# Cross attention on one core: ctx loaded a second time with keys on partitions, instead of turned on TensorE

## The chip, the core and the metric

The kernel runs on one core of one Trainium2 chip. Its inputs and output lie in HBM. The metric is the device time of one execution in microseconds, the median of several runs; lower is better.

Five engines work side by side and wait for each other by semaphores: PE (TensorE, matmuls; its weight loads are shown apart as PEld), DVE (VectorE), ACT (ScalarE), POOL (GpSimd) and SP (SyncE), which here only issues DMAs.

## The reference

`x` is 64 batches of 512 rows of 512 values, `ctx_1024` is 64 batches of 77 keys of 512 values, both float32. In each batch every row of x attends to the 77 keys, and the attended value is added to the row:

```python
scores = jnp.einsum('brd,bfd->brf', H_real, H_fake)
weights = jax.nn.softmax(scores, axis=-1)
context = jnp.einsum('brf,bfd->brd', weights, H_fake)
return H_real + context
```

with `H_real` = x and `H_fake` = ctx_1024. ctx is used twice: as the keys of the scores, where the 512 values have to lie on partitions, and as the values of the context, where the 77 keys have to.

## The kernel before

P is 128. A batch of x is held as `x_sb[s]`, transposed by the host so that the 512 values of a row are C = 4 chunks of 128 partitions, with T = 4 tiles of 128 rows; ctx is held the same way as `ctxT_sb[s]` (128 partitions x 4 chunks x 77 keys). Both have UNROLL = 10 slots. The result of a batch is added into its own `x_sb[s]` and stored from there.

One *step* t does one batch's work in a software pipeline over three batches. PE makes the scores of batch t (`score`, 16 float32 matmuls, which the trace shows as 32 instructions), turns the probabilities of batch t-1 so that keys are on partitions (`turn_probs`, four transposes into `pT_ps`), and multiplies them with ctx for batch t-2 (`attend`, eight float32r matmuls into the four PSUM banks `context`). In `turn_ctx` PE also turns ctx of batch t-1 into the PSUM bank `ctx_ps`, ahead of the scores.

The precision of `attend` comes from splitting each operand into a high part, rounded to float32r, and the low part that is left. With 77 keys there is room on the 128 partitions for some of the cross terms, so that two matmuls a chunk do. The operands are stacked for that: `ctx[s][0]` and `ctx[s][1]` are the two stacks of ctx, `pT[s][0]` and `pT[s][1]` those of the probabilities. Some keys stand in a stack twice: keys 64 to 76 again behind key 76, and keys 0 to 31 again on partitions 96 to 127.

The engines' shares of a step:

- ACT: `high_ctx` (L315, two copies out of `ctx_ps`), `high_probs` (L315, one copy out of `pT_ps`), `exponentiate` (L343, four exps with their row sums), `complete_probs` (L315, one copy).
- DVE: `low_ctx` (L377), `find_max` (L403), `add` chunk 0 (L372), `low_probs0` (L377), `add` chunk 1, `low_probs1` (L377), `invert_sum` (L411), `add` chunks 2 and 3.
- POOL: `normalise` (L218, three forms) of batch t, then `arrange_ctx` (L201 to L203) of batch t+1, which lays the keys out in `ctx_cols` as they have to stand in the stacks, for PE to turn.
- SP: the store of batch t-2 when its four chunks are added (L173), then, once the store of batch t-3 is complete, the load of ctxT and x of batch t+7 into the slot that it leaves (L152, L154). Before the first step SP issues the loads of ten batches.

All DMAs are issued by SP, in this order, in one queue. The order on each engine is written out by hand; the first three steps (PEEL) and the last one stand outside a loop of six rounds of ten steps. `Batch(i, t)` gives the batch's index, its slot (mod 10) and its parity (mod 2), by which the double buffers are chosen. `ctx_ps` and `pT_ps` are one PSUM bank each; the two `scores` banks and four `context` banks make up the eight.

Of the kernel before, what the change touches and what calls it, by code (L numbers as in the profile page):

```python
# [46 lines left out]
WARM = 12  # L47
# [12 lines left out]


def cross_attention(nc, xT, ctxT, outT):
# [4 lines left out]
    assert 0 < Z and 2 * Z <= Q and R == C * P  # L67
    assert UNROLL % 2 == 0 and 2 < AHEAD and C * R * 4 <= 4 * 2048
# [6 lines left out]
    with ExitStack() as stack:  # L75
# [10 lines left out]
        ctxT_sb = [sbuf(f"ctxT_sb{s}", [P, C, K]) for s in range(UNROLL)]  # L86
        identity = sbuf("identity", [P, P])
# [18 lines left out]
        ctx_loaded = [semaphore(f"ctx_loaded{s}") for s in range(UNROLL)]  # L106
        first_loaded = [None] + [semaphore(f"first_loaded{t}") for t in range(1, T)]
# [42 lines left out]
        def _(sp):  # L150
            def load(b):
                sp.dma_start(ctxT_sb[b.slot][:], ctxT[b.index]).then_inc(ctx_loaded[b.slot], DMA)  # L152
                if b.offset > 0:
                    sp.dma_start(x_sb[b.slot][:], xT[b.index]).then_inc(x_loaded[b.slot], DMA)  # L154
                    return

                for t in range(T):
                    sp.dma_start(x_sb[0][:, t], xT[0, :, t]).then_inc(first_loaded[t] if t else x_loaded[0], DMA)  # L158
# [7 lines left out]
            def step(i, t):  # L166
# [7 lines left out]
                if UNROLL <= t + AHEAD < B:  # L174
# [16 lines left out]
        def _(pool):  # L191
# [40 lines left out]
            pool.wait_ge(ctx_loaded[0], DMA)  # L232
            arrange_ctx(Batch(0, 0))
            steps(pool, step, end=B - 1)
            wait_for_sums(Batch(0, B - 1))
            normalise(Batch(0, B - 1))

        @block.tensor
        def _(pe):
# [7 lines left out]
            pe.wait_ge(pads_zeroed, 6)  # L247
# [15 lines left out]
            def turn_ctx(b):  # L263
                pe.wait_ge(ctx_cols_ready, b.index + 1)
                if b.offset >= 1:

                    pe.wait_ge(ctx_low_ready, b.index)
                for c in range(C):
                    last = nc.tensor.transpose(ctx_ps[:, c * P:(c + 1) * P], ctx_cols[b.parity][:, c, :],  # L269
                                               identity[:])  # L270
                last.then_inc(ctx_turned, 1)

            def turn_probs(b):
                pe.wait_ge(probs_ready, b.index + 1)
                if b.offset >= 1:

                    pe.wait_ge(probs_stacked, b.index)
# [195 lines left out]
```

## Time and profile before

| | |
|---|---|
| median of 3 runs | 419.04 us (418.54 to 419.04) |
| the profiled execution's own time | 418.99 us |
| its span | 417.2 us |
| busy: PE, PEld, DVE, ACT, POOL | 405.4, 378.5, 345.1, 224.9, 134.4 us |
| HBM read, written | 77.20 MB, 67.11 MB |
| granted clock of PE | 0.997 of full |

The span is what the profile sees of the program; what lies around it is 418.99 - 417.2 = 1.8 us. Busy shares are averages over the whole span; what stands on the path is told by the chain of waits and by the timeline of one step. A row of the timeline says: start, duration, engine, line, operation, output<-inputs, count of instructions, and in brackets how long the engine was idle before it and what ended that. A matmul row's duration includes the time in which its last results drain, so that it overlaps the next row.

### The profile page before, as it was taken

Reading aid. Unit: us, or ns where it says so; the run is one execution under the profiler, and the core shown is the slowest. Engines: PE = TensorE matmul, PEld = TensorE weight load, DVE = VectorE, ACT = ScalarE, POOL = GpSimd, SP = SyncE. Lnnn points to the kernel's source line nnn. Section 1 sums busy time; section 2 is a strip of 40 time slices with the busy share of each in tenths; the row PEclk is TensorE's granted clock in tenths of the full one; section 3 lists DMA queues with packets and bytes.
Section 4 is the critical chain, followed back from the end, with each engine's and each line's share of the span. In section 5 each row is a group of like instructions: output and inputs, shape, how many; then the busy total and the mean of one; then the engine's idle time right before and its main releaser. Section 6 shows DMA issues by size and latency. Waiting matters only on the chain.

```text
span 417.2 us, 9946 instructions
## 1 busy us (share of the span) xinstructions
PE 405.4 (97%) x3084; PEld 378.5 (91%) x3084; DVE 345.1 (83%) x583; ACT 224.9 (54%) x769; POOL 134.4 (32%) x390
## 2 busy tenths in 40 slices
PE   8999999999999999999999999999999999999992
PEld 7999999999999999999999999999999999999971
DVE  2488888888888888888888888888888888888885
ACT  1655555555655655655655655655655645645651
POOL 1432432432432432432432432342342332342330
PEclk9999999999999999999999999999999999999998
DMA  7999999999999999999999999999999999964438
GB/s 262 420 410 340 384 422 421 379 375 341 389 350 348 385 361 340 387 349 354 382 357 342 382 355 348 378 357 348 376 357 356 369 367 351 374 245 185 201 126 277
DMA packets 32027, 144.45 MB, mean 346 GB/s; under 512 B 3216, under 2 KB 15504, under 8 KB 16016
## 3 DMA queue, kind: packets, MB, share of 16 engines
q1 hardware_dynamic: 32016, 144.32, 93.6%
q8 instruction: 5, 0.08, 0.1%
q14 instruction: 6, 0.05, 0.0%
HBM read 77.20 MB, written 67.11 MB: 346 GB/s over the span
## 4 chain that ended last, share of the span: by engine, by line
PE 94%; DMA 2%; DVE 1%; SPq 1%; issue 0%; ACT 0%; DVEq 0%
PE scores L259 53%; PE context L292 28%; PE pT_ps L279 7%; PE ctx_ps L269 6%; DMA x_sb<-xT 2%; DVE x_sb L372 1%; DVE pT L377 1%; SPq L158 0%; ACT pT L315 0%; SPq L152 0%; DVEq L75 0%; DVE inv_sum L411 0%
## 5 line engine op out<-in xcount | busy, mean ns | idle before, releaser
L259 PE MATMUL scores<-ctxT_sb,x_sb 128*128 128x77 f32 x2048 | 236.5, 274 | 1.0 <-DMA x_sb<-xT 1.0
L259 PEld LDWEIGHTS scores<-ctxT_sb,x_sb 128*128 128x128 f32 x2048 | 233.8, 192 | 1.3 <-issue 1.2
L372 DVE TENSOR_TENSOR x_sb<-context,x_sb 128x512 f32<-128x512 f32 x256 | 170.6, 689 | 29.6 <-PE context L292 25.5
L315 ACT ACTIVATE pT<-pT_ps 128x512 fp32r<-128x512 f32 (+1 forms) x128 | 76.3, 596 | 174.6 <-DVE pT L377 95.6
L218 POOL TENSOR_TENSOR probs<-exps,inv_sum 128x308 f32<-128x308 f32 (+2 forms) x192 | 83.0, 461 | 267.6 <-DVE inv_sum L411 267.6
L292 PE MATMUL context<-pT,ctx 128*128 128x512 f32 x512 | 133.5, 403 | 3.7 <-DVE x_sb L372 3.7
L292 PEld LDWEIGHTS context<-pT,ctx 128*128 128x128 f32 x512 | 91.2, 189 | 20.7 <-issue 4.1
L377 DVE TENSOR_TENSOR pT<-pT_ps,pT 64x512 fp32r<-64x512 f32 (+1 forms) x128 | 88.4, 691 | 5.1 <-ACT pT L315 1.2
L343 ACT ACTIVATE exps<-scores,neg_max 128x77 f32<-128x77 f32 x256 | 79.4, 331 | 8.4 <-DVE neg_max L403 8.4
L315 ACT ACTIVATE ctx<-ctx_ps 128x512 fp32r<-128x512 f32 (+1 forms) x128 | 75.0, 586 | 0.7
L377 DVE TENSOR_TENSOR ctx<-ctx_ps,ctx 77x512 fp32r<-77x512 f32 x64 | 43.9, 686 | 19.3 <-ACT ctx L315 19.3
L343 ACT ACTIVATION_READ_ACCUMULATOR exps<-scores,neg_max 128x1 f32 x256 | 54.7, 214 | 0.0
L269 PEld LDWEIGHTS ctx_ps<-identity,ctx_cols 128*128 128x128 f32 x256 | 31.5, 140 | 8.1
L279 PE MATMUL pT_ps<-identity,probs 128*128 128x128 f32 x256 | 38.5, 273 | 0.0
L269 PE MATMUL ctx_ps<-identity,ctx_cols 128*128 128x128 f32 x256 | 38.2, 271 | 0.0
L403 DVE TENSOR_REDUCE neg_max<-scores 128x4 f32<-128x308 f32 x64 | 30.6, 479 | 8.7 <-PE scores L259 8.4
L279 PEld LDWEIGHTS pT_ps<-identity,probs 128*128 128x128 f32 x256 | 30.1, 151 | 0.1
L201 POOL COPY ctx_cols<-ctxT_sb 128x308 f32<-128x308 f32 x64 | 28.5, 445 | 1.6 <-DMA ctxT_sb<-ctxT 1.6
L203 POOL COPY ctx_cols<-ctxT_sb 128x128 f32<-128x128 f32 x64 | 18.9, 296 | 0.0
L202 POOL COPY ctx_cols<-ctxT_sb 128x52 f32<-128x52 f32 x64 | 14.6, 229 | 0.0
L411 DVE RECIPROCAL inv_sum<-row_sum 128x4 f32<-128x4 f32 x64 | 11.4, 178 | 3.4 <-ACT exps L343 1.4
L243 PE MATMUL context<-ones 128*128 128x512 f32 x12 | 4.9, 580 | 1.5 <-DVE ones L363 1.5
(12 smaller groups left out, 7.5 us busy)
## 6 DMA issues: line engine op xcount, KB each, us to landing
x_sb<-xT SPq DMA_DIRECT2D x63, 1024.0 KB, 6.6
outT<-x_sb SPq DMA_DIRECT2D x62, 1024.0 KB, 4.7
ctxT_sb<-ctxT SPq DMA_DIRECT2D x64, 154.0 KB, 4.6
outT<-x_sb SPq DMA_DIRECT2D x8, 256.0 KB, 3.5
x_sb<-xT SPq DMA_DIRECT2D x4, 256.0 KB, 4.9
```

The lines of the kernel that those rows point to most:

```text
L201: nc.gpsimd.tensor_copy(cols[:, :, 0:K], source[:])
L203: nc.gpsimd.tensor_copy(cols[:, :, 3 * Q:P], source[:, :, 0:Q]).then_inc(ctx_cols_ready, 1)
L218: last = nc.gpsimd.tensor_tensor(probs[b.parity][:, :, cols], source, scale.to_broadcast(list(source.shape)), ALU.mult)
L259: last = nc.tensor.matmul(tiles(scores[b.parity])[:, t, :], x_sb[b.slot][:, t, c, :], ctxT_sb[b.slot][:, c, :], start=(c == 0), stop=(c == ...
L269: last = nc.tensor.transpose(ctx_ps[:, c * P:(c + 1) * P], ctx_cols[b.parity][:, c, :], identity[:])
L279: last = nc.tensor.transpose(pT_ps[:, t * P:(t + 1) * P], probs[b.parity][:, t, :], identity[:])
L292: last = nc.tensor.matmul(context[c][:], ctx[b.parity][n][:, c * P:(c + 1) * P], pT[b.parity][n][:], start=(n == 0), stop=(n == 1))
L315: return nc.scalar.activation(out, in_, ACT.Copy)
L343: last = nc.scalar.activation(exps[s][:, r, :], tiles(scores[s])[:, r, :], ACT.Exp, bias=neg_max[s][:, r:r + 1], accum_out=row_sum[s][:, r ...
L372: nc.vector.tensor_tensor(x, context[c][:].rearrange("p (t r) -> p t r", t=T), x, ALU.add).then_inc(chunk_added, 1)
L377: return nc.vector.tensor_tensor(out, value, high.bitcast(F32), ALU.subtract)
L403: nc.vector.tensor_reduce(neg_max[b.parity][:], tiles(scores[b.parity]), AX.X, ALU.max, negate=True).then_inc(neg_max_ready, 1)
```

## The change

- `ctx` comes from HBM a second time: `ctxN`, made by the host, has the keys on partitions, 96 rows of 512 values a batch (77 keys, keys 64 to 76 again, six rows of zeros). It has ten slots `ctxN_sb` of its own. SP issues its load (`load_rows`) behind the next batch's loads at the start, and behind the same batch's x later.
- `turn_ctx`, `ctx_ps`, `ctx_cols` and `arrange_ctx` are gone. The PSUM bank that is left makes `pT_ps` double.
- The stacks of ctx are made from `ctxN_sb`: the high parts on ACT, now three copies of batch t in step t, behind `high_probs` of batch t-1; the low part on POOL, behind `normalise`. They have five buffers (`STACKS`).
- The order on DVE and ACT in a step changes; 10 warm matmuls instead of 12; the zeros of five stacks are written at the start.

```diff
+STACKS = 5
+        self.stack = offset % STACKS
+        ctxN_sb = [sbuf(f"ctxN_sb{s}", [S, C * P]) for s in range(UNROLL)]
-        ctx_cols = [sbuf(f"ctx_cols{s}", [P, C, P]) for s in range(2)]
-        ctx = [[sbuf(f"ctx{s}_{n}", [P, C * P], F32R) for n in range(2)] for s in range(2)]
+        ctx = [[sbuf(f"ctx{s}_{n}", [P, C * P], F32R) for n in range(2)] for s in range(STACKS)]
-        pT_ps = psum("pT_ps", [P, 512])
-        ctx_ps = psum("ctx_ps", [P, 512])
+        pT_ps = [psum(f"pT_ps{s}", [P, 512]) for s in range(2)]
...
+            def load_rows(b):
+                sp.dma_start(ctxN_sb[b.slot][:], ctxN[b.index]).then_inc(rows_loaded[b.slot], DMA)
...
                     load(b)
+                    load_rows(b)
 
             for t in range(UNROLL):
                 load(Batch(0, t))
+                if t >= 1:
+                    load_rows(Batch(0, t - 1))
+            load_rows(Batch(0, UNROLL - 1))
...
+            def low_ctx(b):
+
+                stack0, stack1 = ctx[b.stack]
+                pool.wait_ge(ctx_high_ready, b.index + 1)
+                nc.gpsimd.tensor_tensor(stack1[0:K, :], ctxN_sb[b.slot][0:K, :], stack0[0:K, :].bitcast(F32),
+                                        ALU.subtract).then_inc(ctx_low_ready, 1)
+
             def step(i, t):
-                b = Batch(i, t + 1)
-                pool.wait_ge(ctx_loaded[b.slot], b.round * DMA + DMA)
-                if t >= 1:
-                    pool.wait_ge(ctx_turned, b.index - 1)
                 wait_for_sums(Batch(i, t))
                 normalise(Batch(i, t))
-                arrange_ctx(b)
+                low_ctx(Batch(i, t))
...
             def turn_probs(b):
                 pe.wait_ge(probs_ready, b.index + 1)
-                if b.offset >= 1:
-
-                    pe.wait_ge(probs_stacked, b.index)
+                if b.offset >= 2:
+
+                    pe.wait_ge(probs_stacked, b.index - 1)
...
             def step(i, t):
-                if t >= 1:
-                    turn_ctx(Batch(i, t - 1))
                 score(Batch(i, t))
                 if t >= 1:
                     turn_probs(Batch(i, t - 1))
...
             def high_ctx(b):
-                stack0, stack1 = ctx[b.parity]
-                act.wait_ge(ctx_turned, b.index + 1)
-                if b.offset >= 2:
-
-                    act.wait_ge(context_ready, b.index * C - C)
-                copy(stack0[:], ctx_ps[:])
-                copy(stack1[3 * Q:P, :], ctx_ps[Q:2 * Q, :]).then_inc(ctx_high_ready, 1)
+                stack0, stack1 = ctx[b.stack]
+                rows = ctxN_sb[b.slot]
+                act.wait_ge(rows_loaded[b.slot], b.round * DMA + DMA)
+
+
+                copy(stack0[0:S, :], rows[:])
+                copy(stack0[3 * Q:P, :], rows[0:Q, :])
+                copy(stack1[3 * Q:P, :], rows[Q:2 * Q, :]).then_inc(ctx_high_ready, 1)
...
             def step(i, t):
-                if t >= 1:
-                    high_ctx(Batch(i, t - 1))
-                    high_probs(Batch(i, t - 1))
                 exponentiate(Batch(i, t))
                 if t >= 1:
+                    high_probs(Batch(i, t - 1))
+                high_ctx(Batch(i, t))
+                if t >= 1:
                     complete_probs(Batch(i, t - 1))
...
             def step(i, t):
-                if t >= 1:
-                    low_ctx(Batch(i, t - 1))
                 find_max(Batch(i, t))
-
                 if t >= 2:
                     add(Batch(i, t - 2), 0)
-                if t >= 1:
-                    low_probs0(Batch(i, t - 1))
+                invert_sum(Batch(i, t))
                 if t >= 2:
                     add(Batch(i, t - 2), 1)
                 if t >= 1:
+                    low_probs0(Batch(i, t - 1))
                     low_probs1(Batch(i, t - 1))
-                invert_sum(Batch(i, t))
                 if t >= 2:
                     for c in range(2, C):
                         add(Batch(i, t - 2), c)
...
+    order = np.concatenate([np.arange(K), np.arange(2 * Q, K)])
+    ctxN = np.zeros((B, 3 * Q, D), np.float32)
+    ctxN[:, :len(order)] = np.asarray(ctx_1024)[:, order]
```

On PE, in a step of the loop, before the change, from the end of one step's attend (context) to the start of the next one's:

```order
L292 MATMUL context<-pT_1,ctx_1 128x512
L264 REGISTER_ALU
L269 MATMUL ctx_ps<-identity,ctx_cols 128x128 x4
L259 MATMUL scores<-ctxT_sb,x_sb 128x77 x16
L279 MATMUL pT_ps<-identity,probs 128x128 x4
L290 ISA
L292 MATMUL context<-pT_0,ctx_0 128x512
```

And the same place after the change:

```order
L280 MATMUL context<-pT_1,ctx_1 128x512
L257 MATMUL scores<-ctxT_sb,x_sb 128x77 x16
L262 REGISTER_ALU
L267 MATMUL pT_ps<-identity,probs 128x128 x4
L278 ISA
L280 MATMUL context<-pT_0,ctx_0 128x512
```

The scores now follow the previous step's attend directly; the four transposes of ctx are gone, and nothing else has moved on PE.

On ACT, one step of the loop before the change, from the exps of batch t to those of the next (L315 is the copy helper):

```order
L343 ACTIVATE exps,row_sum<-scores,neg_max 128x77 x4
L315 ACTIVATE pT_0<-pT_ps 77x512
L322 ISA
L315 ACTIVATE ctx_0<-ctx_ps 128x512
L315 ACTIVATE ctx_1<-ctx_ps 32x512
L315 ACTIVATE pT_1<-pT_ps 128x512
L337 REGISTER_ALU
L343 ACTIVATE exps,row_sum<-scores,neg_max 128x77 x4
```

And after it (the copy helper is L300):

```order
L329 ACTIVATE exps,row_sum<-scores,neg_max 128x77 x4
L300 ACTIVATE pT_1<-pT_ps 128x512
L300 ACTIVATE ctx_0<-ctxN_sb 96x512
L300 ACTIVATE ctx_0<-ctxN_sb 32x512
L300 ACTIVATE ctx_1<-ctxN_sb 32x512
L300 ACTIVATE pT_0<-pT_ps 77x512
L323 REGISTER_ALU
L329 ACTIVATE exps,row_sum<-scores,neg_max 128x77 x4
```

The exps now come ahead of `high_probs` (pT_1), three copies of ctx stand between `high_probs` and `complete_probs` (pT_0), and the scores' maximum is followed by the exps at once.

## Rows read from the trace of the kernel before

**Rows 1.** The page: busy time by engine, and the chain that ended last, by line
```profile
PE 405.4 (97%) x3084; PEld 378.5 (91%) x3084; DVE 345.1 (83%) x583; ACT 224.9 (54%) x769; POOL 134.4 (32%) x390
...
PE scores L259 53%; PE context L292 28%; PE pT_ps L279 7%; PE ctx_ps L269 6%; DMA x_sb<-xT 2%; DVE x_sb L372 1%; DVE pT L377 1%; SPq L158 0%; ACT pT L315 0%; SPq L152 0%; DVEq L75 0%; DVE inv_sum L411 0%
```

**Rows 2.** The timeline of PE in one step: start us, us, engine, line, tiles, count
```profile
202.58 0.60 PE L269 MATMUL ctx_ps<-identity,ctx_cols 128*128 128x128 f32 x4
203.01 3.69 PE L259 MATMUL scores<-ctxT_sb,x_sb 128*128 128x77 f32 x32
206.54 0.60 PE L279 MATMUL pT_ps<-identity,probs 128*128 128x128 f32 x4
206.90 2.08 PE L292 MATMUL context<-pT,ctx 128*128 128x512 f32 x8
208.82 0.60 PE L269 MATMUL ctx_ps<-identity,ctx_cols 128*128 128x128 f32 x4
```

**Rows 3.** Busy time by windows; the last three numbers are clock, DMA share, GB/s
```profile
10.00:30.00 20.00, 19.04 (x155) 18.05 (x154) 12.90 (x24) 11.64 (x44) 6.43 (x19) 1.00 1.02 415
35.00:45.00 10.00, 10.00 (x83) 9.57 (x83) 8.74 (x16) 5.22 (x16) 4.18 (x12) 1.00 0.88 302
45.00:75.00 30.00, 30.00 (x232) 28.14 (x231) 25.74 (x43) 17.39 (x60) 9.84 (x28) 1.00 1.02 417
100.00:350.00 250.00, 250.00 (x1926) 234.79 (x1926) 215.52 (x361) 139.66 (x480) 83.90 (x243) 1.00 1.00 362
```

**Rows 4.** DMA issues from 45 to 75 us: count, KB each, us to landing
```profile
x_sb<-xT SPq DMA_DIRECT2D x5, 1024.0 KB, 7.9
...
ctxT_sb<-ctxT SPq DMA_DIRECT2D x5, 154.0 KB, 5.7
```

**Rows 5.** The timeline of DVE at the start: first maximum and first reciprocal
```profile
9.89 0.48 DVE L403 TENSOR_REDUCE neg_max<-scores 128x4 f32<-128x308 f32 x1 [6.94 <-PE scores L259]
11.77 0.18 DVE L411 RECIPROCAL inv_sum<-row_sum 128x4 f32<-128x4 f32 x1 [1.40 <-ACT exps L343]
```

**Rows 6.** The timeline of DVE in one step
```profile
203.58 0.69 DVE L377 TENSOR_TENSOR pT<-pT_ps,pT 32x512 fp32r<-32x512 f32 x1
204.30 0.18 DVE L411 RECIPROCAL inv_sum<-row_sum 128x4 f32<-128x4 f32 x1
204.51 1.29 DVE L372 TENSOR_TENSOR x_sb<-context,x_sb 128x512 f32<-128x512 f32 x2
```

**Rows 7.** Groups by line and form: busy us, mean ns, idle before
```profile
L218 POOL TENSOR_TENSOR probs<-exps,inv_sum 128x308 f32<-128x308 f32 x64 | 45.0, 703 | 267.6 <-DVE inv_sum L411 267.6
...
L315 ACT ACTIVATE ctx<-ctx_ps 32x512 fp32r<-32x512 f32 x64 | 37.6, 587 | 0.7
...
L218 POOL TENSOR_TENSOR probs<-exps,inv_sum 128x128 f32<-128x128 f32 x64 | 25.8, 403 | 0.0
```

**Rows 8.** The timeline of PE at the start: first stages
```profile
11.24 3.77 PE L259 MATMUL scores<-ctxT_sb,x_sb 128*128 128x77 f32 x32 [0.96 <-DMA x_sb<-xT]
...
19.68 2.10 PE L292 MATMUL context<-pT,ctx 128*128 128x512 f32 x8
...
22.05 3.69 PE L259 MATMUL scores<-ctxT_sb,x_sb 128*128 128x77 f32 x32
```

**Rows 9.** The timeline of the end, from the last scores on
```profile
396.45 3.69 PE L259 MATMUL scores<-ctxT_sb,x_sb 128*128 128x77 f32 x32
...
403.74 2.43 PE L292 MATMUL context<-pT,ctx 128*128 128x512 f32 x8 [0.89 <-DVE x_sb L372]
...
406.01 0.60 PE L279 MATMUL pT_ps<-identity,probs 128*128 128x128 f32 x4
...
408.72 3.92 DVE L372 TENSOR_TENSOR x_sb<-context,x_sb 128x512 f32<-128x512 f32 x6
```

**Rows 10.** The timeline of SP, issues at the start: first stores, first reload
```profile
24.84 6.78 SPq L173 DMA_DIRECT2D outT<-x_sb  x2
37.70 0.36 SPq L152 DMA_DIRECT2D ctxT_sb<-ctxT  x1
```

More of the change, by code:

```diff
@@ L46 @@
 DMA = 16
-WARM = 12
+WARM = 10
+STACKS = 5
 class Batch:
@@ L66, in cross_attention @@
     Z = K - 2 * Q
-    assert 0 < Z and 2 * Z <= Q and R == C * P
-    assert UNROLL % 2 == 0 and 2 < AHEAD and C * R * 4 <= 4 * 2048
+    S = ctxN.shape[1]
+    assert 0 < Z and 2 * Z <= Q and R == C * P and S == 3 * Q
+    assert UNROLL % 2 == 0 and UNROLL % STACKS == 0 and 2 < AHEAD and C * R * 4 <= 4 * 2048
     PEEL = (B - 1) % UNROLL
@@ L106, in cross_attention @@
         ctx_loaded = [semaphore(f"ctx_loaded{s}") for s in range(UNROLL)]
+        rows_loaded = [semaphore(f"rows_loaded{s}") for s in range(UNROLL)]
         first_loaded = [None] + [semaphore(f"first_loaded{t}") for t in range(1, T)]
@@ L154, in load @@
                     sp.dma_start(x_sb[b.slot][:], xT[b.index]).then_inc(x_loaded[b.slot], DMA)
-                    return
-                for t in range(T):
-                    sp.dma_start(x_sb[0][:, t], xT[0, :, t]).then_inc(first_loaded[t] if t else x_loaded[0], DMA)
+                else:
+                    for t in range(T):
+                        sp.dma_start(x_sb[0][:, t], xT[0, :, t]).then_inc(first_loaded[t] if t else x_loaded[0], DMA)
+            def load_rows(b):
+                sp.dma_start(ctxN_sb[b.slot][:], ctxN[b.index]).then_inc(rows_loaded[b.slot], DMA)
             def store_by_chunk(b):
@@ L220, in normalise @@
                 last.then_inc(probs_ready, 1)
+            def low_ctx(b):
[3 more added lines that the diff above has]
+                                        ALU.subtract).then_inc(ctx_low_ready, 1)
             def step(i, t):
-                b = Batch(i, t + 1)
-                pool.wait_ge(ctx_loaded[b.slot], b.round * DMA + DMA)
-                if t >= 1:
-                    pool.wait_ge(ctx_turned, b.index - 1)
                 wait_for_sums(Batch(i, t))
                 normalise(Batch(i, t))
-                arrange_ctx(b)
[L232 to L236, printed above, removed]
+                low_ctx(Batch(i, t))
+            steps(pool, step, end=B)
         @block.tensor
@@ L261, in score @@
                 last.then_inc(scores_ready, 1)
-            def turn_ctx(b):
-                pe.wait_ge(ctx_cols_ready, b.index + 1)
-                if b.offset >= 1:
[L267 to L271, printed above, removed]
             def turn_probs(b):
                 pe.wait_ge(probs_ready, b.index + 1)
-                if b.offset >= 1:
-                    pe.wait_ge(probs_stacked, b.index)
+                if b.offset >= 2:
+                    pe.wait_ge(probs_stacked, b.index - 1)
                 for t in range(T):
-                    last = nc.tensor.transpose(pT_ps[:, t * P:(t + 1) * P], probs[b.parity][:, t, :],
+                    last = nc.tensor.transpose(pT_ps[b.parity][:, t * P:(t + 1) * P], probs[b.parity][:, t, :],
                                                identity[:])
@@ L291, in attend @@
                     for n in range(2):
-                        last = nc.tensor.matmul(context[c][:], ctx[b.parity][n][:, c * P:(c + 1) * P],
+                        last = nc.tensor.matmul(context[c][:], ctx[b.stack][n][:, c * P:(c + 1) * P],
                                                 pT[b.parity][n][:], start=(n == 0), stop=(n == 1))
@@ L305, in _ @@
             steps(pe, step, end=B)
-            turn_ctx(Batch(0, B - 1))
             attend(Batch(0, B - 2))
@@ L355, in _ @@
             steps(act, step, end=B)
-            high_ctx(Batch(0, B - 1))
             high_probs(Batch(0, B - 1))
@@ L363, in _ @@
             nc.vector.memset(ones[:].bitcast(F32), 1.0).then_inc(ones_ready, 1)
-            for s in range(2):
-                for tile in (probs[s][:, :, K + Z:3 * Q], ctx_cols[s][:, :, K + Z:3 * Q], ctx[s][1][2 * Q:3 * Q, :].bitcast(F32)):
-                    nc.vector.memset(tile, 0.0).then_inc(pads_zeroed, 1)
+            for tile in [probs[s][:, :, K + Z:3 * Q] for s in range(2)] + [
+                    ctx[s][1][2 * Q:3 * Q, :].bitcast(F32) for s in range(STACKS)]:
+                nc.vector.memset(tile, 0.0).then_inc(pads_zeroed, 1)
             def add(b, c):
@@ L377, in low @@
                 return nc.vector.tensor_tensor(out, value, high.bitcast(F32), ALU.subtract)
-            def low_ctx(b):
-                stack0, stack1 = ctx[b.parity]
-                if b.offset >= 2:
-                    dve.wait_ge(context_ready, b.index * C - C)
-                dve.wait_ge(ctx_high_ready, b.index + 1)
-                low(stack1[0:K, :], ctx_ps[0:K, :], stack0[0:K, :]).then_inc(ctx_low_ready, 1)
             def low_probs0(b):
@@ L429, in step @@
                         add(Batch(i, t - 2), c)
-            steps(dve, step, end=B - 1)
-            low_ctx(Batch(0, B - 2))
-            find_max(Batch(0, B - 1))
-            low_probs0(Batch(0, B - 2))
-            low_probs1(Batch(0, B - 2))
-            invert_sum(Batch(0, B - 1))
-            for c in range(C):
-                add(Batch(0, B - 3), c)
-            low_ctx(Batch(0, B - 1))
+            steps(dve, step, end=B)
             for c in range(2):
```

26 lines of the change are left out of this document (10 added, 16 removed).

## The prediction

> **What bounds the kernel now.** I read the page first: PE is busy 97% of the span, and of the chain that ended last four PE lines hold nearly everything, scores 53%, context 28%, pT_ps 7%, ctx_ps 6% [rows 1]. So a microsecond taken from PE's stream should be a microsecond of the kernel, unless something close behind takes over. The second view is the timeline of PE in one step [rows 2]: ctx_ps starts at 202.58, scores at 203.01, pT_ps at 206.54, context at 206.90 and the next ctx_ps at 208.82. A step is 6.24 us, without a gap. Its parts by starts are 0.43 + 3.53 + 0.36 + 1.92.
>
> The third view is the busy time by windows with the DMA's rate [rows 3], because the change adds bytes. From 100 to 350 us the queue moves 362 GB/s. That is demand: 1024 KB of x in, as many out, and 154 KB of ctxT [rows 4] are 2.255 MB a step, and 2.255 / 6.24 is 361. Its DMA share is 1.00 there, which looks like a full queue, but the same column reads 1.02 at 415 GB/s (10 to 30 us, loads alone) and 1.02 at 417 (45 to 75 us, loads and stores, while the queue makes up what it lost at the start). I take the rate, not the share: 417 is the measured capacity for this mixture, with some 15% to spare now.
>
> **The change, part by part.** *Turning ctx on PE goes.* 64 groups of four transposes are removed. In a steady step the scores would start where ctx_ps starts now: 0.43 us by the timeline's starts. The four instructions' 0.60 us includes the drain that lies under the next group, so I don't take it. Since 3.53 + 0.36 + 1.92 is 5.81, the rest of the step is unchanged. Bounds: 0.36 (the price of the other group of four) and 0.60. I take 0.43.
>
> *Does the new order keep PE fed?* One step, counted from the start of its scores. The scores end at 3.69 [rows 2], so find_max starts at 3.73. The first step, which has nothing else in its way, shows 1.88 from the maximum to the reciprocal (9.89 to 11.77) [rows 5]; now exps again follow the maximum directly, so the reciprocal is at 5.61. Behind it DVE has an add (0.21 after it, 204.30 to 204.51), then two subtractions and an add with 0.72 between starts (203.58 to 204.30), then two adds in 1.29 [rows 6]: 5.82, 6.54, 7.26, 7.98, and the end at 9.27. The next find_max can start at 9.54. DVE's serial chain is thus 5.54 of 5.81: covered, by 0.27 only. ctx's subtraction is no longer in it.
>
> ACT: exps until 5.5, high_probs to 6.1, then three ctx copies. No row shows ACT reading SBUF; the nearest is its 32x512 copy from PSUM, 587 ns [rows 7]. I take 0.59 each, so high_ctx ends at 7.9 and complete_probs (which needs DVE's second subtraction, 7.95) at 8.55. attend(t-1) asks for it at 9.71. Cover 1.2 us: the copies could cost up to 0.95 each without PE waiting. Lower end: nothing, they are hidden.
>
> POOL: three copies (under 1 us) go, one 77x512 subtraction comes. Its 128x308 form takes 703 ns and the 128x128 form 403 [rows 7], a slope of 1.67 ns an element, so 512 elements are 0.703 + 204 x 1.67 = 1.04 us. It starts behind high_ctx at 7.9 and is queued ahead of the next normalise at 11.6. Even at twice the price it ends by 10.0. What attends to it is two steps later. POOL is busy 32% of the span now [rows 1]. None of this enters the sum.
>
> *The start.* Scores of batch 1 start at 11.24 after waiting 0.96 for x [rows 8]. The rows of batch 0 are queued behind x of batch 1, so that stays, and two warm matmuls fewer, other memsets and the first ctx_ps change nothing ahead of it. Then attend(0), at 19.68 now, must wait for a longer ACT list: scores end 15.01, maximum and exps (1.88 less the last hand-over) until 16.8, then high_probs, three copies and complete_probs at 0.59 each, 19.8. It starts 0.25 later, and without ctx_ps the scores of batch 3 start at 22.05 + 0.25 - 0.43, that is 21.87: 0.2 gained (0 to 0.9).
>
> *The 60 steps* from there to the last scores [rows 8, 9]: (396.45 - 22.05) / 60 is 6.24 without exception. At 5.81 they are 25.8 shorter.
>
> *The end.* Now attend(62) starts 7.29 after the last scores' start (403.74 - 396.45) [rows 9]. After, it waits for complete_probs at 8.55, because high_ctx(63) stands ahead of it on ACT and two adds ahead of the subtractions on DVE. It then runs unstalled (1.92 to pT_ps, where it took 406.01 - 403.74 = 2.27), so pT_ps, the subtractions and the last six adds come 8.6 + 1.92 - 9.56 = 0.96 later, where 9.56 is 406.01 - 396.45.
>
> Sum: -0.2 - 25.8 + 1.0 = -25.0. The profiled execution took 418.99 (span 417.2), so it becomes 394.0; the median of 419.04 is the same to 0.05. I forecast 394.0.
>
> *The second load, the disputed term.* 96 x 2048 bytes are 0.1966 MB a step, 12.6 MB in all. Demand becomes 2.4515 MB / 5.81 = 422 GB/s against a capacity of 417: the queue needs 5.41 + 0.47 = 5.88 us a step. It costs time only once its lead is used up. The lead: x of batch t+7 is issued after step t's last add (9.3 after its scores start, as above, plus 1.1 for store and ctxT) and lands 7.9 later in a backlog [rows 4]; it is needed 7 x 5.81 = 40.7 after. That leaves 22.4. Used at the start: the first reload went out at 37.70 [rows 10], held by the first store, which stood behind ten preloaded batches. Ten rows transfers put it 10 x 0.1966 / 0.417 = 4.7 later, at 42.4, where step 3 alone would allow 21.87 + 9.3 + 0.5 = 31.7: 10.7 behind. The weak stretch from 35 to 45 us (302 GB/s, [rows 3]) costs 120 / 417 x 10 = 2.9 more. So 13.6. Then 53 steps x 0.07 add 3.7: 17.3 of 22.4. It holds, with 5 us to spare. After the last load only 1.05 MB a step remain (2.5 us in 5.81), and the backlog is gone before the last stores.
>
> The price of a rows transfer is between 0.46 (by bytes at the best full rate) and 0.63: x takes 1.0486 / 0.417 = 2.51 us for 8192 bytes on each of 128 partitions, and 2048 bytes are a quarter of that if 96 partitions don't go faster than 128. I take 0.47, the row nearest being the ctxT loads that are part of the 417.
>
> The Trainium skill, "SBUF — State Buffer", section Door 1: The DMA port swizzle, says that partitions 0 to 63 all lie behind the eight even ports, so that a transfer to 96 partitions loads eight ports with 8 partitions each and eight with 4. By its 27.2 GB/s a port a rows transfer would be 0.131 MB / 218 GB/s = 0.60 us, an estimate from that page, close to the upper end above. No row of before shows a 96-partition transfer.
>
> **The rivals.**
> *The lead runs out.* At 0.63 the queue's pace is 6.04: 13.6 + 53 x 0.23 = 25.8, 3.4 over the lead, and PE waits for x in the last ten steps: 397.4. At the 302 GB/s of the weak stretch a rows transfer is 0.65: 398.4. A lead 3 us shorter on top gives 401. For it: only 5 us to spare, and the start's backlog is my own sum. Against: 30 us at 417. It decides from a pace of 5.81 + 8.8 / 53 = 5.98, or 410 GB/s.
>
> *DVE's chain sets the step.* If hand-overs cost 0.1 a step more than its 0.27 of cover, the step is 5.91 and the kernel 6 later: 400. For: 5.54 of 5.81. Against: each price is from a row.
>
> *The queue is full already.* If 362 GB/s at share 1.00 is the ceiling, a step needs 6.77: 13.6 + 53 x 0.96 = 64.5, 42 over the lead: 436, slower than before. One mechanism, at SP's reload, and it makes the kernel slower from 5.81 + (25.0 + 8.8) / 53 = 6.45 us a step, below 380 GB/s. Against it stands the row of 417 for 30 us of the same mixture.
>
> The Trainium skill, "HBM Reference", section Specifications, gives a core about 358 GB/s of its stack's bandwidth, which is this rival: 2.4515 / 0.358 is 6.85 us a step, some 440 us. The same page's section Access says that a core streaming alone measures about 425; by rows 3 this case agrees with that, not with 358.
>
> *It doesn't do what it says:* a PE step bound by something under the transposes, so that their 0.43 is filled by waiting: 418 to 420. PE's rows leave no gap for it.
>
> **How the numbers follow.** The forecast 0.66, the lead 0.18, DVE's chain 0.08, the full queue 0.05, no effect 0.03. The range runs from 390.5 (a gain of 0.49 a step) to 402, which takes in both middle rivals. This kernel can't tell less than 0.2% (0.8 us) from no change: faster 0.92, within 0.03, slower 0.05.
>
> **What would show it.** PE's scores start on each other at 5.81, with no idle ahead of scores L257; 4 transposes a step, not 8. DVE's last add of a step ends 0.2 to 0.3 before the next find_max. ACT's copies near 590 ns, POOL's subtraction near 1.04 us. A DMA rate of 415 to 422 from 50 to 340 us, x landing 8 to 10 us after issue. I am wrong if PE waits for x_sb late in the run, or if the windows settle below 410 GB/s.

## The result: slower, 429.6 us, and the profile after

The changed kernel takes 429.56 us (median of 4 runs, 426.23 to 431.97), the one before 418.79 in the same comparison: a ratio of 1.0247, interval 1.0213 to 1.028. The forecast was 394.0 in 390.5 to 402. The profiled execution took 430.55 (span 428.7).

The page after, its busy line and the chain that ended last, answer to [rows 1]:

```profile
PE 397.1 (93%) x2826; PEld 363.8 (85%) x2826; DVE 299.4 (70%) x520; ACT 268.4 (63%) x833; POOL 164.9 (38%) x262
...
DMA outT<-x_sb 44%; PE scores L257 23%; PE context L280 11%; DMA x_sb<-xT 4%; PE pT_ps L267 3%; SPq L161 2%; SPq L152 2%; SPq L154 2%; DVE x_sb L357 0%; SPq L158 0%; ACT exps L329 0%; SPq L176 0%; DVE pT L362 0%; SPq L175 0%; DVEq L78 0%
```

PE was nearly the whole chain before; now it is under two fifths of it, and stores hold 44%: SP may reload a slot only when its store is complete. The transposes of ctx are gone from PE, yet its busy time fell by 8 us only, where 27.5 were to go: some of what is left ran at half clock, and a group of matmuls with a gap behind it is counted with its drain (3.77 us for 3.53 to the next start).

Two more views tell the same. The first two lines say what SP waited for before the change, the third after it (us in total, times, longest); the last two are the issues of the stores, before and after, with the time to landing:

```profile
SPq L173 <- DVE x_sb L372: 249.9, 61, 7.5
SPq L152 <- DMA outT<-x_sb: 16.0, 7, 5.8
...
SPq L152 <- DMA outT<-x_sb: 231.8, 54, 10.2
...
outT<-x_sb SPq DMA_DIRECT2D x62, 1024.0 KB, 4.7
...
outT<-x_sb SPq DMA_DIRECT2D x62, 1024.0 KB, 11.2
```

Before, SP waited for DVE to finish a batch; after, it waits in all 54 reloads for a store to land. Two stores are under way at a time, so two steps take one landing and the issues behind it: stores of the chain start at 235.45 and 248.74, 13.3 us apart.

In the middle of the run, before x is short, PE's timeline (start, duration, engine, line) answers to [rows 2]:

```profile
162.93 3.69 PE L257 MATMUL scores<-ctxT_sb,x_sb 128*128 128x77 f32 x32
166.46 0.60 PE L267 MATMUL pT_ps<-identity,probs 128*128 128x128 f32 x4
166.81 2.07 PE L280 MATMUL context<-pT,ctx 128*128 128x512 f32 x8
168.72 3.47 PE L257 MATMUL scores<-ctxT_sb,x_sb 128*128 128x77 f32 x30
```

A step is 5.79 us with no gap, as forecast (5.81). From about 200 us on it looks otherwise; here is the chain of waits after, in order of time (start, duration, what):

```profile
248.74 11.21 DMA outT<-x_sb
...
260.64 9.48 DMA x_sb<-xT
270.12 0.23 issue
270.35 3.79 PE scores L257 x32
```

A store takes 11.2 us, then the load of x of the same slot 9.5, then the scores that waited for it start. The timeline of SP after, its first stores and first reload, and two loads of x with 29 others between them:

```profile
32.39 7.19 SPq L176 DMA_DIRECT2D outT<-x_sb  x2
50.05 0.36 SPq L152 DMA_DIRECT2D ctxT_sb<-ctxT  x1
...
104.79 0.33 SPq L154 DMA_DIRECT2D x_sb<-xT  x1
...
300.91 0.33 SPq L154 DMA_DIRECT2D x_sb<-xT  x1
```

The reload that the forecast put at 42.4 goes out at 50.05 ([rows 10] had 37.70). Over the 30 steps between the two loads of x the queue's pace is (300.91 - 104.79) / 30 = 6.54 us, where I had 5.88; over all 53 steps, from the first reload to the last at 393.01, it is 6.47. The windows after (busy time of PE, PEld, DVE, ACT, POOL; then clock, DMA share, GB/s), against [rows 3]:

```profile
10.00:30.00 20.00, 18.32 (x84) 17.78 (x84) 4.53 (x10) 10.31 (x36) 6.13 (x11) 0.57 1.04 327
...
75.00:175.00 100.00, 100.00 (x759) 94.32 (x758) 79.93 (x139) 72.41 (x229) 44.02 (x69) 1.00 1.01 385
200.00:300.00 100.00, 91.15 (x667) 81.34 (x666) 70.51 (x122) 62.92 (x196) 39.57 (x61) 1.00 1.01 371
```

From 10 to 30 us the queue does nothing but preload. Before it moved 415 GB/s there, now 327, although the only new thing in it is the 96-partition transfer of the rows. The DMA share is above 1 in both: it tells nothing of the rate. The other surprise is the clock, 0.57 in that window, the lower of PE's two levels for most of it (1.2 of 2.4 GHz). PE's start after, against [rows 8]:

```profile
11.68 7.04 PE L257 MATMUL scores<-ctxT_sb,x_sb 128*128 128x77 f32 x32 [2.42 <-DMA x_sb<-xT]
18.51 1.06 PE L267 MATMUL pT_ps<-identity,probs 128*128 128x128 f32 x4
19.37 6.94 PE L257 MATMUL scores<-ctxT_sb,x_sb 128*128 128x77 f32 x32
...
29.67 3.69 PE L257 MATMUL scores<-ctxT_sb,x_sb 128*128 128x77 f32 x32
```

PE waited 2.42 us for x of batch 1 (0.96 before), and the next 32 matmuls took 7.04 us where they took 3.77. The scores of batch 3 start at 29.67, not at 21.87. The Trainium skill, "TensorE: Matmul & The Clock Gate", Part 1, says that PE's default state is the throttled one and that sustained activity releases it; the rows agree that the lower level follows a wait, with 11.24 in [rows 8] as the case of a shorter one that it did not follow.

### The profile page after: what moved, and what is told of

It reads as the page before. It is cut to its first block, busy times and chain, and to the rows that moved or that the text cites. A ratio compares the mean times of both kernels' runs of the same rounds, so it can differ in the third digit from the quotient of the medians.

```text
span 428.7 us, 9174 instructions
## 1 busy us (share of the span) xinstructions
PE 397.1 (93%) x2826; PEld 363.8 (85%) x2826; DVE 299.4 (70%) x520; ACT 268.4 (63%) x833; POOL 164.9 (38%) x262
## 4 chain that ended last, share of the span: by engine, by line
DMA 48%; PE 37%; SPq 7%; issue 6%; DVE 1%; ACT 0%; DVEq 0%; ACTq 0%
DMA outT<-x_sb 44%; PE scores L257 23%; PE context L280 11%; DMA x_sb<-xT 4%; PE pT_ps L267 3%; SPq L161 2%; SPq L152 2%; SPq L154 2%; DVE x_sb L357 0%; SPq L158 0%; ACT exps L329 0%; SPq L176 0%; DVE pT L362 0%; SPq L175 0%; DVEq L78 0%
## 5 line engine op out<-in xcount | busy, mean ns | idle before, releaser
L257 PEld LDWEIGHTS scores<-ctxT_sb,x_sb 128*128 128x128 f32 x2048 | 244.1, 197 | 31.9 <-issue 28.3
L257 PE MATMUL scores<-ctxT_sb,x_sb 128*128 128x77 f32 x2048 | 246.5, 280 | 17.8 <-issue 13.9
L280 PE MATMUL context<-pT,ctx 128*128 128x512 f32 x512 | 138.3, 414 | 5.4 <-issue 5.4
L300 ACT ACTIVATE ctx<-ctxN_sb 32x512 fp32r<-32x512 f32 (+1 forms) x192 | 120.8, 629 | 2.7 <-DMA ctxN_sb<-ctxN 1.2
L280 PEld LDWEIGHTS context<-pT,ctx 128*128 128x128 f32 x512 | 95.3, 196 | 23.4 <-issue 6.0
L226 POOL TENSOR_TENSOR ctx<-ctxN_sb,ctx 77x512 fp32r<-77x512 f32 x64 | 81.4, 1272 | 48.5 <-ACT ctx L300 48.5
L300 ACT ACTIVATE pT<-pT_ps 128x512 fp32r<-128x512 f32 (+1 forms) x128 | 76.9, 601 | 9.0 <-PE pT_ps L267 4.0
L329 ACT ACTIVATION_READ_ACCUMULATOR exps<-scores,neg_max 128x1 f32 x256 | 52.0, 203 | 0.0
L267 PE MATMUL pT_ps<-identity,probs 128*128 128x128 f32 x256 | 39.8, 279 | 0.0
L241 PEld LDWEIGHTS context<-ones 128*128 128x128 f32 x10 | 3.0, 312 | 2.2 <-DVE ones L348 1.5
L351 DVE MEMSET ctx<- 32x512 f32 x5 | 2.4, 485 | 0.4 <-issue 0.2
## 6 DMA issues: line engine op xcount, KB each, us to landing
outT<-x_sb SPq DMA_DIRECT2D x62, 1024.0 KB, 11.2
```

Of the source, the lines that this page charges most:

```text
L226: nc.gpsimd.tensor_tensor(stack1[0:K, :], ctxN_sb[b.slot][0:K, :], stack0[0:K, :].bitcast(F32), ALU.subtract).then_inc(ctx_low_ready, 1)
L257: last = nc.tensor.matmul(tiles(scores[b.parity])[:, t, :], x_sb[b.slot][:, t, c, :], ctxT_sb[b.slot][:, c, :], start=(c == 0), stop=(c == ...
L267: last = nc.tensor.transpose(pT_ps[b.parity][:, t * P:(t + 1) * P], probs[b.parity][:, t, :], identity[:])
L280: last = nc.tensor.matmul(context[c][:], ctx[b.stack][n][:, c * P:(c + 1) * P], pT[b.parity][n][:], start=(n == 0), stop=(n == 1))
L300: return nc.scalar.activation(out, in_, ACT.Copy)
L329: last = nc.scalar.activation(exps[s][:, r, :], tiles(scores[s])[:, r, :], ACT.Exp, bias=neg_max[s][:, r:r + 1], accum_out=row_sum[s][:, r ...
```

## The experiments

Each kernel ran beside the kernel before on the same chip. I use one number throughout: what a rows transfer costs in the preloads. It is (MB of a batch's loads / rate from 10 to 30 us) less 1.2063 / 0.415 = 2.91 us of ctxT and x alone. For the changed kernel: 1.4029 / 0.327 = 4.29, so 1.38 us. The forecast had 0.47. For the later stretch, of loads and stores mixed, I compare the time from one reload to the next, as the mean from the first reload to the last.

### The second load taken away after the first ten batches

```diff
-                    load_rows(b)
...
-                act.wait_ge(rows_loaded[b.slot], b.round * DMA + DMA)
+                act.wait_ge(rows_loaded[b.slot], DMA)
```

> The changed kernel with ctxN loaded only for the first ten batches; later batches make their ctx stacks from those stale rows, so the context is wrong after batch 9, and the work of every engine is the same. It takes 54 of 64 rows transfers (10.6 MB) away and nothing else. If the second load is what made the change slower, by whatever mechanism, PE's step is 5.79 to 5.81 to the end and no wait for x is left: 54 x 0.44 are gained on before, against a start that loses about 8 us (scores of batch 3 at 29.7 in the changed kernel, 22.05 before) and an end 1 later: 418.8 - 26.4 + 7.6 + 1 = 401, and 393 to 395 if the start recovers. If instead the new order of ACT, DVE and POOL is at fault, it stays above 418.

402.05 us (ratio 0.9571, 0.9501 to 0.964), against the 401 that the sum with the slow start gives. PE is busy 96% of the span and its waits for x after the start are gone. So the reorganised work of ACT, DVE and POOL is not at fault; the second load costs some 28 us, and the start, still at clock 0.57, about 8.

This run also shows what the queue does without rows in it:

```profile
75.00:175.00 100.00, 100.00 (x757) 94.26 (x756) 79.71 (x139) 72.71 (x230) 43.75 (x69) 1.00 1.01 375
200.00:300.00 100.00, 100.00 (x764) 94.51 (x764) 80.07 (x139) 71.88 (x223) 44.97 (x69) 1.00 1.01 388
...
outT<-x_sb SPq DMA_DIRECT2D x62, 1024.0 KB, 10.2
```

A store takes 10.2 us to land, so the queue is backed up here too, and yet it moves 375 and 388 GB/s, not 417; 412 only from 300 to 350 us. Its reloads go out from 51.59 to 358.14, 5.78 us a step, where the forecast had 5.41 for these transfers. PE never waits, since the lead suffices.

### The rows padded to 128 partitions

```diff
-        ctxN_sb = [sbuf(f"ctxN_sb{s}", [S, C * P]) for s in range(UNROLL)]
+        ctxN_sb = [sbuf(f"ctxN_sb{s}", [P, C * P]) for s in range(UNROLL)]
...
-    ctxN = np.zeros((B, 3 * Q, D), np.float32)
+    ctxN = np.zeros((B, P, D), np.float32)
```

> The changed kernel with ctxN padded to 128 partitions (128 x 2048 bytes, a third more bytes in the rows transfer); ACT and POOL read the same 96 and 77 rows. Theory of the shape: 96 partitions are spread over the 16 DMA engines six each, so that an engine writes partitions other than those that its x and ctxT packets go to, and engines get in each other's way; with 128 partitions that is gone, ten preloads run at 415 GB/s as before (not 327), the mixture near 417, a step needs 2.517 / 0.417 = 6.04, total 400 to 408, faster than before. Theory of bytes and packets: 2 KB packets are dear whatever their partitions (1.1 to 1.4 us for 96 of them by the changed kernel's first 30 us), so 128 cost a third more: 436 to 445.

412.97 us (0.9833, 0.9765 to 0.99; faster than before, though the interval does not exclude a gain under 2%): a third more bytes in the transfer, and 17 us less than the changed kernel. Its windows:

```profile
10.00:30.00 20.00, 18.81 (x151) 17.95 (x151) 11.12 (x22) 15.61 (x50) 9.58 (x16) 1.00 1.03 412
75.00:175.00 100.00, 100.00 (x764) 94.51 (x763) 80.19 (x139) 71.97 (x223) 44.54 (x69) 1.00 1.02 416
200.00:300.00 100.00, 94.67 (x700) 85.65 (x699) 73.39 (x128) 66.22 (x206) 41.06 (x64) 1.00 1.01 388
```

The preloads run at 412 GB/s again, which makes this transfer 1.468 / 0.412 - 2.91 = 0.66 us for 262 KB, against 1.38 for 197 KB. The theory of bytes is out. The time was above the 400 to 408 expected, because the rate falls from 416 to 388 later; see the end.

### The same bytes on 128 partitions

```diff
-                sp.dma_start(ctxN_sb[b.slot][:], ctxN[b.index]).then_inc(rows_loaded[b.slot], DMA)
+                sp.dma_start(ctxN_sb[b.slot][:, 0:3 * P], ctxN[b.index]).then_inc(rows_loaded[b.slot], DMA)
...
-    ctxN = np.zeros((B, 3 * Q, D), np.float32)
+    ctxN = np.zeros((B, P, 3 * P), np.float32)
```

> The changed kernel with the rows transfer as 128 partitions x 1536 bytes: exactly the bytes of the changed kernel's, in 128 packets instead of 96; the last 128 values of each row are zeros in place of ctx, so the last chunk of the context is wrong. Shape: 2.4515 / 0.417 = 5.88 a step, 394 to 404. Bytes: as the changed kernel, 425 to 432. Packet count: above it, 435 or more.

403.93 us (0.9621, 0.9536 to 0.9707). Not a byte less than the changed kernel, 32 packets more a batch, and 26 us faster. The transfer costs 1.4029 / 0.412 - 2.91 = 0.50 us. The one thing that differs in the queue is how the bytes are spread over partitions. Of the 26 us, 6.6 are the first reload (43.47 for 50.05), and 53 steps at 6.12 for 6.47 make the other 19:

```profile
10.00:30.00 20.00, 18.75 (x102) 18.38 (x103) 6.48 (x14) 12.72 (x38) 7.27 (x12) 0.66 1.03 412
```

### The rows transfers alone, in the kernel before

```diff
+            def load_rows(b):
+                if b.offset >= UNROLL:
+                    sp.wait_ge(rows_loaded[b.slot], b.round * DMA)
+                sp.dma_start(ctxN_sb[b.slot][:], ctxN[b.index]).then_inc(rows_loaded[b.slot], DMA)
...
                     load(b)
+                    load_rows(b)
```

> The kernel before with the 96 x 2048 byte rows transfers added at the places where the changed kernel has them, into buffers that nobody reads: the one part alone. If a step of the queue needs 6.4 to 6.5 us with them, above the 6.24 of PE, the lead runs out here too and the time is 422 to 432. If the queue can take them in 5.88 us, as predicted, the time stays at 419 and the cause lies in the changed kernel's other parts.

430.16 us (1.0246, 1.0145 to 1.0348), the changed kernel's time. The old kernel's 6.24 us a step were above what I took for the queue's need of 5.88; it was slowed by 11 us all the same, with 6.51 us from reload to reload. From 10 to 30 us it shows 331 GB/s:

```profile
10.00:30.00 20.00, 18.45 (x114) 17.90 (x113) 8.44 (x16) 9.09 (x34) 5.20 (x15) 0.74 1.03 331
```

### 112 partitions

```diff
-        ctxN_sb = [sbuf(f"ctxN_sb{s}", [S, C * P]) for s in range(UNROLL)]
+        ctxN_sb = [sbuf(f"ctxN_sb{s}", [7 * 16, C * P]) for s in range(UNROLL)]
...
-    ctxN = np.zeros((B, 3 * Q, D), np.float32)
+    ctxN = np.zeros((B, 7 * 16, D), np.float32)
```

> The changed kernel with ctxN padded to 112 partitions (seven for each of the 16 DMA engines, 224 KB), read as before. 96 partitions moved the preloads at 327 GB/s, 128 at 412. Theory A, out of step: whenever the partitions don't split over the engines as those of x do (eight each), an engine's packets go where another engine's x packets go, and all of them slow down; then 112 is as bad as 96 or worse, 1.1 to 1.6 us for a rows transfer, 310 to 335 GB/s from 10 to 30 us, 428 to 436 in all. Theory B, crowding: a transfer costs what its fullest eighth of the partitions costs, 2048 bytes a partition, whatever their number; then 112 costs as much as 128, 400 to 412 GB/s in the preloads, about 410 to 413 in all. B has trouble with 96 already, which should then have cost no more than 128.

438.29 us (1.0459, 1.0428 to 1.049): worse than both 96 and 128. Its preloads:

```profile
10.00:30.00 20.00, 18.20 (x83) 17.45 (x84) 5.44 (x12) 10.96 (x36) 6.57 (x12) 0.57 1.04 334
```

That is 1.4357 / 0.334 - 2.91 = 1.39 us, within theory A's 1.1 to 1.6 and against the 0.63 of theory B; the whole came out above A's 428 to 436 too. Crowding on the fullest partitions is out: 128 partitions hold everything that 112 do, and are twice as cheap.

### 64 partitions, the same bytes

```diff
-                sp.dma_start(ctxN_sb[b.slot][:], ctxN[b.index]).then_inc(rows_loaded[b.slot], DMA)
+                sp.dma_start(ctxN_sb[b.slot][0:2 * Q, :], ctxN[b.index]).then_inc(rows_loaded[b.slot], DMA)
...
-    ctxN = np.zeros((B, 3 * Q, D), np.float32)
+    ctxN = np.zeros((B, 2 * Q, 6 * P), np.float32)
```

> The changed kernel with the rows transfer as 64 partitions x 3072 bytes (the bytes of the changed kernel; only keys 0 to 63 get there, the others stay zero, so the context is wrong). Theory A (out of step: four partitions an engine): 1.1 us or more for a transfer, preloads at 335 GB/s or less, 428 or more in all. Theory B (crowding): half the partitions, so the bytes go at half the rate, 0.1966 / 0.208 = 0.94 us; preloads at 1.403 / (2.89 + 0.94) = 366 GB/s, a step 5.41 + 0.94 = 6.35, in all 418 to 426.

446.38 us in the profiled run, 458.74 in the other, which has no trace. Preloads at 280 GB/s:

```profile
10.00:30.00 20.00, 17.26 (x79) 16.93 (x80) 3.82 (x10) 10.71 (x35) 5.12 (x8) 0.57 1.04 280
```

The transfer costs 2.10 us, four times the same bytes on 128 partitions, and far above B's 0.94. Together, from the preloads:

| rows transfer | KB | GB/s, 10 to 30 us | us a transfer | us from reload to reload |
|---|---|---|---|---|
| 64 x 3072 B | 192 | 280 | 2.10 | 6.62 |
| 96 x 2048 B (the change) | 192 | 327 | 1.38 | 6.47 |
| 112 x 2048 B | 224 | 334 | 1.39 | 6.59 |
| 128 x 2048 B | 256 | 412 | 0.66 | 6.29 |
| 128 x 1536 B | 192 | 412 | 0.50 | 6.12 |
| none after the first ten | 0 | | | 5.78 |

The cost doesn't follow bytes or packets. In the preloads it is the price of the bytes (at 415 GB/s) where all 128 partitions take part, and 2.5 to 4.4 times that otherwise. In the mixed stretch a rows transfer costs less, 0.69 us for 96 x 2048 B and 0.34 for 128 x 1536 B as differences from the last line, but the same bytes are again twice as dear on 96 partitions. There SP lets two stores stand at most, and no run let more: how much of the pace in that stretch is the engines' and how much this order of waits is open. The preloads wait for no store, so the shape's effect stands without it. That a transfer of another partition count gets in the way of the x transfers around it, because an engine then serves other partitions than for x, is what fits; which engine wrote which partition no run shows, so this part is argued. The Trainium skill, "DMA: Bandwidth & Descriptors", section The descriptor swizzle, gives the picture for it: of 128 partitions each engine gets eight that lie behind one port of its own. The table agrees in so far as only 128 is cheap.

### The forecast's kernel without the second load's price

The kernel of the first experiment, with its ten preloads on 128 partitions and 12 warm matmuls:

```diff
-WARM = 10
+WARM = 12
...
-                    load_rows(b)
...
+    ctxN = np.zeros((B, P, D), np.float32)
```

> The changed kernel with ctxN of 128 partitions loaded for the first ten batches only, and 12 warm matmuls in place of 10; later batches use those stale rows, so their context is wrong. It is the prediction's compute without the second load's cost, and with the clock at 1.00 from 10 to 30 us as in the run with 128 partitions. The prediction's sum gives -25 on before: 393 to 395. If the start at half clock (0.57 from 10 to 30 us in the changed kernel) is an independent loss of this order on PE, it shows here again and the time is near 400 to 402.

Four runs, 392.90, 394.19, 400.33 and 401.29. The profiled one is the first, with full clock from 10 to 30 us. Its PE timeline, at the start and at the end:

```profile
11.15 3.77 PE L256 MATMUL scores<-ctxT_sb,x_sb 128*128 128x77 f32 x32 [0.33 <-DMA x_sb<-xT]
...
21.77 3.69 PE L256 MATMUL scores<-ctxT_sb,x_sb 128*128 128x77 f32 x32
...
369.39 3.69 PE L256 MATMUL scores<-ctxT_sb,x_sb 128*128 128x77 f32 x32
...
377.95 2.06 PE L279 MATMUL context<-pT,ctx 128*128 128x512 f32 x8 [2.60 <-issue]
379.85 0.60 PE L266 MATMUL pT_ps<-identity,probs 128*128 128x128 f32 x4
```

The forecast's sum, term by term: scores of batch 3 at 21.87, here 21.77; 60 steps of 5.81, here (369.39 - 21.77) / 60 = 5.79; attend(62) 8.6 after the last scores, here 8.56; the last pT_ps 10.5 after, here 10.46. The total of 394.0, here 392.9. The queue was not where the forecast had it, 5.84 us from reload to reload for 5.41, but PE had lead enough. The mean clock of the four runs was 0.994, 0.987, 0.973 and 0.963, in the order of their times, so the two slower ones are probably slow starts of 7 to 8 us; they have no trace.

### Matmuls in the wait for x of batch 1

```diff
                 score(Batch(i, t))
+                if t == 0:
+                    for n in range(10):
+                        nc.tensor.matmul(context[n % C][:], ones[:, 0:P], ones[:], start=True, stop=True)
```

> The changed kernel with ten matmuls on ones between the scores of batch 0 and of batch 1, where PE waits 2.4 us for x and its clock then shows 0.57 from 10 to 30 us. Nothing else changes. If the slow start is a loss of its own, the time falls by about 7.8 us (the scores of batch 3 start near 22 instead of 29.7), to 421 to 423. If the queue alone sets the end, it stays within 2 us of the changed kernel, 427 to 431, and what is gained at the start is waited away later. In both cases the clock is near 1.00 from 10 to 30 us.

430.06 us (1.0256, 1.0201 to 1.0311): nothing gained. Yet the start was repaired, as its PE timeline shows, and the first reload hardly came sooner (its SP timeline):

```profile
12.60 3.69 PE L257 MATMUL scores<-ctxT_sb,x_sb 128*128 128x77 f32 x32
...
23.14 3.69 PE L257 MATMUL scores<-ctxT_sb,x_sb 128*128 128x77 f32 x32
```

```profile
29.08 3.98 SPq L176 DMA_DIRECT2D outT<-x_sb  x2
49.14 0.36 SPq L152 DMA_DIRECT2D ctxT_sb<-ctxT  x1
```

The scores of batch 3 start 6.5 us earlier (23.14 for 29.67), the reload 0.9 earlier (49.14 for 50.05). PE just uses up its lead sooner. In the changed kernel the queue sets the end, whatever the start does.

### A candidate: ctxT and 128 rows in one transfer

```diff
-        ctxT_sb = [sbuf(f"ctxT_sb{s}", [P, C, K]) for s in range(UNROLL)]
-        ctxN_sb = [sbuf(f"ctxN_sb{s}", [S, C * P]) for s in range(UNROLL)]
+        ctx_sb = [sbuf(f"ctx_sb{s}", [P, C * K + C * P]) for s in range(UNROLL)]
+        ctxT_sb = [tile[:, 0:C * K].rearrange("p (c k) -> p c k", c=C) for tile in ctx_sb]
+        ctxN_sb = [tile[:, C * K:] for tile in ctx_sb]
...
-                sp.dma_start(ctxT_sb[b.slot][:], ctxT[b.index]).then_inc(ctx_loaded[b.slot], DMA)
+                sp.dma_start(ctx_sb[b.slot][:], ctx_dram[b.index]).then_inc(ctx_loaded[b.slot], DMA)
...
-                copy(stack0[0:S, :], rows[:])
-                copy(stack0[3 * Q:P, :], rows[0:Q, :])
+                copy(stack0[:], rows[:])
```

> A candidate: ctxT and the rows, padded to 128 partitions with keys 0 to 31 on partitions 96 to 127, in one transfer of 128 x 3280 bytes, one copy instead of two for the first stack, 14 warm matmuls. Same bytes as with 128 partitions, but 64 transfers and 8192 packets fewer. If the queue is slowed by small packets and by the number of transfers, 404 to 410. If by bytes alone, 411 to 414 as with 128 partitions. Both are faster than before.

403.79 us (0.9656, 0.9616 to 0.9695), 3.4% faster than before and 9 us less than with the padded transfer by itself. Its queue moves the same bytes faster:

```profile
10.00:30.00 20.00, 18.48 (x100) 17.90 (x100) 5.36 (x12) 9.02 (x33) 6.41 (x12) 0.66 1.02 419
75.00:175.00 100.00, 100.00 (x762) 94.44 (x761) 80.06 (x139) 62.09 (x209) 44.74 (x71) 1.00 1.01 421
200.00:300.00 100.00, 100.00 (x762) 94.42 (x761) 79.60 (x138) 60.86 (x206) 43.63 (x68) 1.00 1.01 412
```

The edit also takes a copy from ACT and adds warm matmuls, but PE never waits for ACT in these steps; the rate is what changed: 421 for 416, and 412 for 388. Whether fewer transfers or larger packets did it, the run doesn't separate.

### The candidate with its first wait filled

The same six lines as above, with `range(6)`, in the candidate.

> The candidate with ctxT and 128 rows in one transfer, with six matmuls on ones between the scores of batch 0 and of batch 1 (PE waits 1.5 us for x there, and the clock shows 0.66 from 10 to 30 us in that run). There PE hardly waits for x later on, so a start at full clock should be kept to the end: 396 to 399, 5 to 7 less. If the queue takes it back, 402 to 404.

402.56 us (0.9607, 0.9583 to 0.9631), the best of all, 3.9% below before; against the candidate itself the difference is within the intervals. The start is at full clock, and PE then waits for x again, from about 278 us on: between 200 and 300 us its busy time is 99.43 us, where the candidate's was 100.00. What was gained ahead was mostly taken back by the queue, as in the changed kernel, where I had expected to keep it:

```profile
10.00:30.00 20.00, 19.47 (x151) 18.01 (x150) 9.58 (x19) 12.21 (x45) 8.63 (x15) 1.00 1.01 417
...
200.00:300.00 100.00, 99.43 (x751) 92.67 (x749) 78.82 (x137) 60.60 (x204) 43.60 (x68) 1.00 1.01 406
```

## Why the prediction was wrong, point by point

- *Turning ctx goes, 0.43 a step:* right. 5.79 in the changed kernel while x is there, and over all 60 steps without the second load.
- *DVE's chain covered by 0.27:* right. The changed kernel's timeline of DVE shows find_max at 160.86, the last adds from 165.02 to 166.31, and 0.35 of idle before the next find_max, which waits for PE:

```profile
166.66 0.48 DVE L380 TENSOR_REDUCE neg_max<-scores 128x4 f32<-128x308 f32 x1 [0.35 <-PE scores L257]
```

- *ACT's copies 0.59, POOL's subtraction 1.04:* a little low, 0.63 and 1.27, inside the covers of 0.95 and twice the price. No effect:

```profile
L226 POOL TENSOR_TENSOR ctx<-ctxN_sb,ctx 77x512 fp32r<-77x512 f32 x64 | 81.4, 1272 | 48.5 <-ACT ctx L300 48.5
L300 ACT ACTIVATE ctx<-ctxN_sb 32x512 fp32r<-32x512 f32 x128 | 80.3, 627 | 1.5
```

- *The start, "two warm matmuls fewer, other memsets and the first ctx_ps change nothing ahead of it":* wrong. Their times were hidden, but they had kept PE busy: PE was through with batch 0 at 9.26, not 10.28, and x of batch 1 also came 0.44 later (11.68 for 11.24). So the wait grew from 0.96 to 2.42 us, and PE's clock halved until 28 us. With ten warm matmuls too, the run with 128 x 2048 B waited 0.78 us and kept the full clock, so the removed work alone doesn't decide it. 7.8 us, had the queue not set the end.
- *The price of a rows transfer, 0.47 us with 0.46 to 0.63 as bounds:* wrong, and the step on which the sign of the result turned: the same bytes on 128 partitions gave 403.93, 25.6 us less. It was 1.38 in the preloads and about 0.7 later. I priced bytes, and bytes per partition; both are right for 128 partitions (0.50 for 128 x 1536 B, 0.66 for 128 x 2048 B) and neither bounds a transfer to fewer. No row of before had one, and that 96 partitions would take no longer than 128 with as many bytes each was assumed, not read. The port rule that I cited gave 0.60, and it too is a bound from one transfer alone, without what it does to its neighbours.
- *The queue's 5.41 us a step for x, ctxT and the store, from the 417 GB/s of 30 us:* wrong, and the second failed step. Without any rows after the first ten the reloads went out every 5.78 us (5.84 in the run with the forecast's compute), at 375 GB/s from 75 to 175 us and 388 from 200 to 300, with stores that took over 10 us to land. With 128 x 1536 B the queue moved 402 from 75 to 175 us and 398 from 200 to 300. So of the 6.47 - 5.88 = 0.59 by which a step was too long, some 0.4 is this term and 0.2 the rows.
- *The lead of 22.4 us and its use:* the mechanism was right and is the first rival. With the measured numbers in the same working: the first reload came at 50.05, 18.4 after the 31.7 that the forecast's step 3 alone would allow; 53 steps at 6.47 - 5.81 add 35.0; the lead is 20.8, as x lands 9.5 after its issue and not 7.9. That is 32.6 beyond the lead, 426.6. The end adds 4.0: from the last scores at 403.01 it takes 25.7 us, 21.7 in the run with the forecast's compute (attend(62) alone takes 411.65 to 414.89, at the lower clock, for 377.95 to 379.85). Together 430.6, against 430.55 profiled; with roundings of this size the closeness is partly luck.
- *The full queue at 362 GB/s:* its mechanism, SP held at every reload, is what happened, and its limit held: slower from 6.45 us a step, and 6.47 was measured. But 362 is no ceiling: the queue moved 416 GB/s for 100 us with 128 partitions, 421 in the joined form. The prediction's figure of about 425 for a core streaming alone stands in the Trainium skill, "HBM Reference", under Specifications, not Access.
- *Slips in the working that change nothing:* the weak stretch is 115 / 417 x 10 = 2.8, not 2.9, and attend(0) at 19.8 for 19.68 is 0.1 later, not 0.25 (19.83 in the run with the forecast's compute).

## What to carry to other kernels

Price a new transfer by its partition count before its bytes: in this kernel a transfer to 64, 96 or 112 partitions among 128-partition ones cost 2.5 to 4.4 times its bytes in the preloads, and padding it to 128, or joining it to a transfer that has 128, made it cheap. When a kernel is bound by one engine, ask of every added DMA what the queue needs a step, and how much lead the slots hold; the DMA share of the profile says 1.0 at 327 and at 417 GB/s alike, while the time in which a store lands (4.7 us before, 11.2 after) and what SP waits for do tell. Don't take a rate that held for 30 us as the pace of the whole run. Work removed from PE ahead of a wait lengthens the wait, and the clock after it can cost more than the work did (at the start here 1.0 us of work, and 7.8 us until batch 3).

## What was not expected of the hardware

The preload rate by the shape of one small transfer in three (280 to 412 GB/s for the same 192 KB) is the main thing. A wait of 2.4 us on PE was followed by some 16 us at the lower clock. One thing stays open: x, ctxT and stores alone moved 375 GB/s (75 to 175 us), 388 (200 to 300) and 412 (300 to 350), each with stores 10 us under way, where 30 us of the kernel before show 417, and with 128 partitions the saturated queue falls from 416 GB/s (75 to 175 us) to 388 (200 to 300 us), with the same transfers in the same order, and the joined form only from 421 to 412. Nothing was tried that tells why.
